# A transformer layer on one core: the front stage turns x as loaded, and the stream normalises the rows it needs again

## The chip, the cores and the metric

The kernel runs on one core of a Trainium2 chip. TensorE (PE) multiplies matrices; VectorE (DVE), ScalarE (ACT) and GpSimd (POOL) compute on tiles; SyncE (SP) issues the transfers between HBM and the on-chip memory. The metric is the device time of one execution in microseconds (us), median of several runs; lower is better.

## The reference

For x of 16 batches x 512 tokens x 256 channels (8192 rows):

```python
xn = (x - mean(x)) / sqrt(var(x) + 1e-5)             # per token
# attention on xn: 16 heads of 64, causal softmax, then Wo and a bias bo
attn = softmax(mask(q @ k.T / 8)) @ v ; attn = concat(attn) @ Wo + bo
# mixture of experts on xn: 16 experts, the best 2 of each token
gate = sigmoid(xn @ gate_w + gate_b); values, indices = top_k(gate, 2)
mlp(z, wg, wu, wd) = (silu(z @ wg) * (z @ wu)) @ wd   # inner width 128
out = x + attn + (xn + mlp(xn, shared) + sum_of_two(value * mlp(xn, expert)))
```

## The kernel before, in words

The program has two blocks, one after the other: an engine enters the second (`stream`) when all have left the first (`stage_a`).

**The front, `stage_a`, lines 70 to 335.** It walks over the 16 batches b. SyncE loads x (512 KB, `load_x`) into a ring of four buffers, stores the normalised rows to HBM (`store`) and between them loads the attention weights: six slices of 512 KB of Wq, Wk and Wv, then Wo (1024 KB) and the shared expert's weights (three times 128 KB). VectorE takes mean and variance (`moments`, L244 and L248), the reciprocal of the deviation (L253) and normalises into `xn` (L259). TensorE turns `xn` by eight transposes of 128x128 (L303), ScalarE copies the turned batch out of PSUM (L204), TensorE multiplies it by the gate weights (L312: two matmuls of 512 columns into 16 partitions), ScalarE copies these logits (L216), TensorE turns them back (L321: four transposes), VectorE adds the gate bias (L267). Each weight is split into a high half, rounded to the fp32r type by ScalarE (`split`, L209), and a low half, the remainder (`split` on VectorE, L273). Batch 0 leaves a turned copy for attention. TensorE's order is: transposes of b, logits of b-1, logits back of b-2.

**The stream, `stream`, from line 338.** It runs steps u from -3 to 131; step u handles pair of heads u % 8 of batch u // 8, with work of several neighbours in it: transposes of the probabilities of u (L723), scores of u+1 (L734), projections of u+2 (L696, L709), output projection of u-2 (L764), weighing of v (L748). VectorE drains scores (L1022), inverts sums (L1028), takes the low halves of k and q (L1033) and of the weighed values (L1044), adds projected output (`add_out`, L1058). GpSimd multiplies the probabilities by the inverses (`normalise`, L1351): first those of query tiles 3 and 1, later 2 and 0; TensorE transposes the first 24 and the last 16 blocks in that order. Steps 0 to 15 also rank the experts. Steps 15 to 46 scatter the normalised rows to a queue sorted by expert: SyncE loads rows back (`load_rows`), GpSimd issues four indirect transfers a step at the step's end (`scatter`, L1314). Even steps from 18 on also split one expert's weights on VectorE (L1187, `split_pack`). Steps 52 to 92 compute the experts. Once a batch, `load_normal` fetches the next batch's normalised rows; TensorE turns them in step 8b+3 (`turn`, L791) and GpSimd adds them to the output sum (`add_normal`, L1300).

The stream's first work on GpSimd is the low halves of Wo and of the shared weights (L1354, L1356), for which VectorE waits at step -1 (`late_split`).

The order is the code's: each engine runs its own program in order and waits on semaphores. No planner stands between.

Of the kernel before, what the change touches and what calls it, by code (L numbers as in the profile page):

```python
# [21 lines left out]
F32 = mybir.dt.float32  # L22
# [3 lines left out]
ALU = mybir.AluOpType  # L26
# [43 lines left out]
def stage_a(nc, ins, dram, keep):  # L70

    with ExitStack() as ctx:
# [9 lines left out]
        DEEP = 4  # L82
        ident = sb("ident", [P, P])
        x_in = [sb(f"x_in{r}", [P, QT, D]) for r in range(DEEP)]
        xn, turned = [], []
        for r in range(DEEP):
            at = nc.sbuf_base
            xn.append(sb(f"xn{r}", [P, QT, D]))
            turned.append(nc.alloc_sbuf_tensor_at(f"a_turned{r}", [P, QT, D], F32R, offset=at))
        xt = [sb(f"xt{r}", [P, KD, T]) for r in range(2)]  # L90
        stats = [sb(f"stats{r}", [P, QT, 6]) for r in range(2)]
        mean_var = [sb(f"mean_var{r}", [P, QT, 2]) for r in range(2)]
        std = [sb(f"std{r}", [P, QT]) for r in range(2)]
        rstd = [sb(f"rstd{r}", [P, QT]) for r in range(2)]
        gate_b = sb("gate_b", [P, E])
        gate_w = sb("gate_w", [P, KD, E])
        eps = sb("eps", [P, 1])
        staged = sb("staged", [P, 6 * H * DK])
        wo_in, shared_in = keep["wo_in"], keep["shared_in"]
        al, al_r = [], []  # L100
        for r in range(2):
            at = nc.sbuf_base
            al.append(sb(f"al{r}", [E, T]))
            al_r.append(nc.alloc_sbuf_tensor_at(f"a_al_r{r}", [E, T], F32R, offset=at))
# [3 lines left out]
        lb_ps = [pb(f"lb_ps{r}", [P, QT, P]) for r in range(2)]  # L108

        x_loaded = [sem(f"x_loaded{r}") for r in range(DEEP)]  # L110
        xn_stored = [sem(f"xn_stored{r}") for r in range(DEEP)]
# [3 lines left out]
        first_hi, first_lo = sem("first_hi"), sem("first_lo")  # L115
        lg_ready, al_done, lb_ready, lg_out = sem("lg_ready"), sem("al_done"), sem("lb_ready"), sem("lg_out")
# [10 lines left out]
        probs = keep["gates"]  # L127
# [12 lines left out]
        loads.append((wo_src, wo_in[:, :, :], [wo[:, hl, :, :] for hl in range(2)]))  # L140
        HERE = len(loads) - 1

        def staged_like(view, part):
            return view if len(part.shape) == 3 else view.rearrange("p (j h) d -> p j h d", h=2)

        with nc.Block() as block:  # L146
            @block.sync
            def _(sp):
                def load_x(b):
                    if b >= DEEP:  # L150
                        sp.wait_ge(xn_done, b - DEEP + 1)
                    sp.dma_start(x_in[b % DEEP][:, :, :], x_src[b]).then_inc(x_loaded[b % DEEP], DMA)

                def store(b):
                    sp.wait_ge(xn_done, b + 1)
                    sp.dma_start(dram["xn"][b], xn[b % DEEP][:, :, :]).then_inc(xn_stored[b % DEEP], DMA)
# [6 lines left out]
                for b in range(1, DEEP):  # L163
                    load_x(b)
# [1289 lines left out]
```

## Time and profile before

| what | value |
|---|---|
| median of 3 runs | 1892.37 us (1892.1 to 1893.67) |
| profiled execution, span from the first to the last instruction | 1890.5 us |
| TensorE busy | 1844.1 us, 98% |
| VectorE busy | 1399.4 us, 74% |
| ScalarE busy | 1228.5 us, 65% |
| GpSimd busy | 1003.3 us, 53% |
| front: first matmul of the stream starts at | 84.37 us |

The profile is of one execution. Busy time of TensorE counts overlapping matmuls once, so 98% does not say that it runs at its peak. A row of the timeline gives start, duration, engine, line, operation, tiles written and read, and in brackets the idle time before it with what ended it.

### The profile page before, as it was taken

Reading aid. Unit: us, or ns where it says so; the run is one execution under the profiler, and the core shown is the slowest. Engines: PE = TensorE matmul, PEld = TensorE weight load, DVE = VectorE, ACT = ScalarE, POOL = GpSimd, SP = SyncE. Lnnn points to the kernel's source line nnn. Section 1 sums busy time; section 2 is a strip of 40 time slices with the busy share of each in tenths; the row PEclk is TensorE's granted clock in tenths of the full one; section 3 lists DMA queues with packets and bytes.
Section 4 is the critical chain, followed back from the end, with each engine's and each line's share of the span. In section 5 each row is a group of like instructions: output and inputs, shape, how many; then the busy total and the mean of one; then the engine's idle time right before and its main releaser. Section 6 shows DMA issues by size and latency. Waiting matters only on the chain.

```text
span 1890.5 us, 53361 instructions
## 1 busy us (share of the span) xinstructions
PE 1844.1 (98%) x20422; PEld 1675.4 (89%) x20422; DVE 1399.4 (74%) x4092; ACT 1228.5 (65%) x3354; POOL 1003.3 (53%) x1506
## 2 busy tenths in 40 slices
PE   5899999999999999999999999999999999999998
PEld 2489899999999998999999999999999999998987
DVE  7688887777777776666766776676676788788886
ACT  4566666666676666666666666666666666666664
POOL 0144437786767763343343333433442767776774
PEclk9999999999999999999999999999999999999999
DMA  9645302434343422445455445446443132323222
GB/s 262 217 169 187 133 23 69 148 101 149 116 143 111 148 72 96 140 158 184 146 163 177 153 153 195 147 147 194 155 145 105 57 114 87 107 89 102 88 75 65
DMA packets 158603, 249.91 MB, mean 132 GB/s; under 512 B 27280, under 2 KB 112528, under 8 KB 158352
## 3 DMA queue, kind: packets, MB, share of 16 engines
q1 hardware_dynamic: 134688, 150.79, 24.2%
q0 software_dynamic: 23664, 95.70, 15.8%
q8 instruction: 166, 2.72, 0.6%
q14 instruction: 85, 0.70, 0.1%
HBM read 151.54 MB, written 94.90 MB: 130 GB/s over the span
## 4 chain that ended last, share of the span: by engine, by line
PE 93%; DMA 1%; DVE 0%; ACT 0%; POOL 0%; issue 0%; SPq 0%; POOLq 0%; DVEq 0%
PE d_bank L696 19%; PE d_bank L748 15%; PE d_bank L734 13%; PE d_bank L723 12%; PE d_bank L709 9%; PE d_bank L764 9%; PE d_bank L822 6%; PE d_bank L809 3%; PE d_bank L780 2%; PE d_bank L832 2%; DMA d_x<-queued_rows 1%; PE d_bank L769 1%; PE d_bank L791 1%; POOL d_probs L1351 0%; ACT d_probs L893 0%
## 5 line engine op out<-in xcount | busy, mean ns | idle before, releaser
L1351 POOL TENSOR_SCALAR d_probs<-d_probs,d_inverse 128x512 f32<-128x512 f32 (+3 forms) x1024 | 551.2, 553 | 689.6 <-DVE d_inverse L1028 689.3
L893 ACT ACTIVATE d_probs<-d_probs,d_bias 128x512 f32<-128x512 f32 (+3 forms) x1024 | 562.7, 552 | 154.2 <-DVE d_bias L1022 154.2
L1022 DVE CUSTOM_DVE_ANT_0 d_probs<-d_bank,mask 128x512 f32<-128x512 f32 (+3 forms) x1024 | 430.0, 485 | 1.5 <-PE d_bank L734 1.4
L696 PE MATMUL d_bank<-d_xnt,wqk_all 128*128 128x512 f32 x1536 | 404.4, 399 | 0.6 <-PEq L146 0.6
L696 PEld LDWEIGHTS d_bank<-d_xnt,wqk_all 128*128 128x128 f32 x1536 | 271.1, 188 | 51.2 <-issue 0.7
L748 PE MATMUL d_bank<-d_probs_t,d_v 128*64 128x128 f32 x5120 | 307.8, 275 | 0.1
L748 PEld LDWEIGHTS d_bank<-d_probs_t,d_v 128*64 128x64 f32 x5120 | 276.9, 137 | 16.8 <-issue 5.0
L734 PE MATMUL d_bank<-d_ks,d_qs 64*128 64x512 f32 (+3 forms) x3072 | 273.3, 323 | 4.7 <-issue 3.0
L734 PEld LDWEIGHTS d_bank<-d_ks,d_qs 64*128 64x128 f32 x3072 | 241.0, 186 | 21.0 <-issue 4.5
L723 PEld LDWEIGHTS d_bank<-ident_r,d_probs_moved 64*128 64x128 f32 x5120 | 221.0, 135 | 26.0 <-issue 26.0
L723 PE MATMUL d_bank<-ident_r,d_probs_moved 64*128 64x64 f32 x5120 | 235.4, 245 | 3.6 <-POOL d_probs L1351 3.5
L911 ACT ACTIVATE d_out_t<-d_bank 128x512 fp32r<-128x512 f32 x128 | 76.5, 597 | 232.2 <-PE d_bank L748 232.2
L886 ACT ACTIVATE d_probs_t<-d_bank 128x512 f32<-128x512 f32 (+1 forms) x384 | 188.3, 525 | 40.8 <-PE d_bank L723 24.4
L764 PEld LDWEIGHTS d_bank<-wo_all,d_out_t 128*128 128x128 f32 x1536 | 199.2, 188 | 12.3 <-issue 1.7
L1015 DVE COPY d_probs_t<-d_bank 128x512 f32<-128x512 f32 (+1 forms) x384 | 206.1, 592 | 1.0 <-PE d_bank L723 1.0
L764 PE MATMUL d_bank<-wo_all,d_out_t 128*128 128x256 f32 x1536 | 204.7, 279 | 1.5 <-DVE d_out_t L1044 1.5
L709 PEld LDWEIGHTS d_bank<-wv_all,d_xnt 128*128 128x128 f32 x1536 | 196.2, 188 | 10.8
L709 PE MATMUL d_bank<-wv_all,d_xnt 128*128 128x256 f32 x1536 | 198.1, 278 | 0.0
L893 ACT ACTIVATION_READ_ACCUMULATOR d_probs<-d_probs,d_bias 128x1 f32 x1024 | 193.5, 189 | 0.0
L1044 DVE TENSOR_TENSOR d_out_t<-d_bank,d_out_t 128x512 fp32r<-128x512 f32 x128 | 88.2, 689 | 108.6 <-ACT d_out_t L911 108.5
L1342 POOL DMA_INDIRECT d_rows<-routed_rows,slot x128 | 134.7, 1052 | 34.5 <-issue 34.4
L1314 POOL DMA_INDIRECT queued_rows<-d_rows,slot x128 | 129.6, 1012 | 34.9 <-issue 34.6
(126 smaller groups left out, 2162.9 us busy)
## 6 DMA issues: line engine op xcount, KB each, us to landing
queued_rows<-d_zeros SPq DMA_DIRECT2D x79, 256.0 KB, 2.4
d_x<-queued_rows SPq DMA_DIRECT2D x79, 256.0 KB, 3.9
routed_rows<-d_y SPq DMA_DIRECT2D x79, 256.0 KB, 2.8
expert_rows<-d_w SPq DMA_DIRECT2D x32, 384.0 KB, 3.1
a_x_in<-in_L_attn_x SPq DMA_DIRECT2D x16, 512.0 KB, 8.3
xn_rows<-a_xn SPq DMA_DIRECT2D x16, 512.0 KB, 4.9
d_normal<-xn_rows SPq DMA_DIRECT2D x32, 256.0 KB, 3.3
d_base<-in_L_attn_x SPq DMA_DIRECT2D x32, 256.0 KB
```

The source lines that it names most:

```text
L696: last = pe.matmul(to[:, :], wqk[:, n % PAIRS, "qk".index(kind), wa, k, :], xnt[n // PAIRS % 2][:, xb, k, :], start=first, stop=(k == KD - ...
L709: last = pe.matmul(to[:, t * 2 * P:(t + 1) * 2 * P], xnt[b % 2][:, xa, k, tok * P:(tok + 1) * P], wv[:, wb, k, cols], start=(k == 0 and (x ...
L723: last = pe.transpose(to[r][:, off:off + DK].bitcast(F32R), moved[half(r), i, h, j * P:(j + 1) * P], ident[half(r), half(r)])
L734: last = pe.matmul(to[h][:, at * P:at * P + cols], qs[r][qa][half(h), i * P:(i + 1) * P], ks[r][kb][half(h), 0:cols], start=(n == 0), stop ...
L748: last = pe.matmul(to[half(h), i * P:(i + 1) * P], v[u // 2 % 2][:, j, col:col + DK], probs_t[fill][:, h, at + j, :], start=(j == 0), stop ...
L764: last = pe.matmul(to[:, s * D:(s + 1) * D], out_t[g % 2][oa][:, j, cols], wo[:, wb, g % 4 * GROUP + j, :], start=(j == 0 and n == 0), sto ...
L886: act.activation(probs_t[fill][:, :, :, half(0)], bank(f"t{fill}", u)[:, 0:2 * slots * DK].rearrange("p (h j n) -> p h j n", h=2, n=DK), A ...
L893: act.activation(part, part, ACT.Exp, bias=bias[:, i, h:h + 1], scale=-1.0, accum_out=total[which][:, at % 4:at % 4 + 1]).then_inc(exp_don ...
L1015: dve.tensor_copy(probs_t[fill][:, :, :, half(1)], bank(f"t{fill}", u, 1)[:, 0:2 * slots * DK].rearrange("p (h j n) -> p h j n", h=2, n=DK ...
L1022: dve.tensor_tensor_reduce(out=probs[:, i, h, 0:cols], in0=bank(f"s{fill}", u, h)[:, at * P:at * P + cols], in1=mask[:, T - cols:T], scale ...
L1342: pool.indirect_dma_start(out=rows[m % 4 // 2][:, m % 2 * 2 + n, :], out_offset=None, in_=dram["routed"][:, :], in_offset=bass.IndirectOff ...
L1351: pool.tensor_scalar(part, part, inverse[which][:, at % 4:at % 4 + 1], 1.0, ALU.mult, ALU.mult).then_inc(norm_done, 1)
```

## The change

1. In the front the ring of x gets six buffers in place of four, and TensorE turns x as loaded (batch 0 alone is normalised first). The mean is taken out by the weights: `sum_weights` averages the gate weights over the channels, `centre` subtracts that, and the deviation is multiplied in when the logits are taken (`take_logits`, two VectorE instructions a batch).
2. The logits are made in four strips of 32 partitions, one for each 128 tokens: eight matmuls of 128 columns a batch in place of two of 512, one ScalarE copy of 128x128, one transpose back.
3. No normalised rows are stored. `moments` (mean and inverse deviation of every token) stay on chip. The stream loads x instead, and VectorE normalises it in place: `normalise_rows`, two instructions in each of the steps 15 to 46, between the low half of q and `add_out`, and `normalise_batch`, two instructions in step 8b+2 (same place) and two in step 8b+3 (ahead of the second inversion), for 15 batches. `scatter` waits for `rows_made`, `turn` and `add_normal` for `normal_made`. `load_normal` moves from the second half of step 8b+2 to its first half.
4. GpSimd makes the low halves of all but the Wq slices in the front; the two at the start of the stream and `late_split` are gone. The weights' high halves on ScalarE start two batches later.

SyncE in the front, around the weight slices of Wk and Wv. Before:

```order
L168 DMA a_staged<-in_L_attn_Wk 128x16x64
L152 DMA a_x_in<-in_L_attn_x 128x4x256
L156 DMA xn_rows<-a_xn 128x1024
L168 DMA a_staged<-in_L_attn_Wv 128x16x64
L152 DMA a_x_in<-in_L_attn_x 128x4x256
```

Now:

```order
L166 DMA a_staged<-in_L_attn_Wk 128x16x64
L155 DMA a_x_in<-in_L_attn_x 128x4x256
L166 DMA a_staged<-in_L_attn_Wv 128x16x64
L155 DMA a_x_in<-in_L_attn_x 128x4x256
L166 DMA a_staged<-in_L_attn_Wv 128x16x64
```

The store of a batch between two loads is gone.

VectorE in the front, one late batch with no weight split. Before:

```order
L244 BN_STATS a_stats<-a_x_in 128x6 x4
L248 BN_AGGR a_mean_var<-a_stats 128x2 x4
L253 RECIPROCAL a_rstd<-a_std 128x4
L259 TENSOR_SCALAR a_xn<-a_x_in,a_mean_var,a_rstd 128x256 x4
L267 TENSOR_TENSOR gates<-a_lb_ps,a_gate_b 128x64
```

Now:

```order
L247 BN_STATS a_stats<-a_x_in 128x6 x4
L251 BN_AGGR moments<-a_stats 128x2 x4
L256 RECIPROCAL moments<-a_std 128x4
L276 TENSOR_TENSOR gates<-a_lb_ps,moments 128x64
L280 TENSOR_TENSOR gates<-gates,a_gate_b 128x64
```

The four normalising instructions left; the logits take two in place of one.

VectorE in the stream at step 18, where one expert's weights are split (d_w from d_raw), a batch is prepared and rows are scattered. Before:

```order
L1028 RECIPROCAL d_inverse<-d_total 128x4
L1033 TENSOR_TENSOR d_qs<-d_bank,d_qs 128x512
L1058 TENSOR_TENSOR d_base<-d_bank,d_base 128x512
L1187 TENSOR_TENSOR d_w_1043<-d_raw_1046,d_w_1043 128x768
L1044 TENSOR_TENSOR d_out_t<-d_bank,d_out_t 128x512
```

Now:

```order
L1061 TENSOR_TENSOR d_qs<-d_bank,d_qs 128x512
L1086 TENSOR_SCALAR d_normal_in<-d_normal_in,moments 128x256 x2
L1079 TENSOR_SCALAR d_rows_1005<-d_rows_1005,moments 128x256 x2
L1100 TENSOR_TENSOR d_base<-d_bank,d_base 128x512
L1229 TENSOR_TENSOR d_w_1009<-d_raw_1012,d_w_1009 128x768
L1072 TENSOR_TENSOR d_out_t<-d_bank,d_out_t 128x512
```

Four normalising instructions stand between the low half of q and `add_out`; in most steps from 15 to 46 it is two.

The diff, cut to what is spoken of:

```diff
@@ stage_a, SyncE
                     if b >= DEEP:
-                        sp.wait_ge(xn_done, b - DEEP + 1)
+                        sp.wait_ge(stats_done, b - DEEP + 1)
+                        sp.wait_ge(xt_ready, (b - DEEP + 1) * KD)
...
-                for b in range(1, DEEP):
+                for b in range(1, 4):
                     load_x(b)
-                for b in range(B):
-                    store(b)
-                    if b < len(loads):
-                        sp.dma_start(loads[b][1], loads[b][0]).then_inc(stage_loaded[b], DMA)
-                    if b + DEEP < B:
-                        load_x(b + DEEP)
+                for n in range(B - 4):
+                    if n < len(loads):
+                        sp.dma_start(loads[n][1], loads[n][0]).then_inc(stage_loaded[n], DMA)
+                    load_x(n + 4)
...
@@ stage_a, GpSimd
+                for n in range(ON_VECTOR, len(loads)):
+                    view, parts = loads[n][1:]
+                    pool.wait_ge(stage_hi, n + 1)
+                    pool.tensor_tensor(parts[LO], staged_like(view, parts[HI]), parts[HI].bitcast(F32), ALU.subtract
+                                       ).then_inc(stage_used, 1)
...
@@ stage_a, ScalarE
-                    if 2 <= b < 2 + len(loads):
-                        split(b - 2)
+                    if 4 <= b < 4 + len(loads):
+                        split(b - 4)
...
@@ stage_a, TensorE
                     for k in range(KD):
-                        last = pe.matmul(lg_ps[b % 2][0:E, :], gate_w[:, k, :], xt[b % 2][:, k, :], start=(k == 0),
-                                         stop=(k == KD - 1))
+                        for q in range(QT):
+                            last = pe.matmul(lg_ps[b % 2][q * STRIP:(q + 1) * STRIP, 0:P], gate_c[:, k, :],
+                                             xt[b % 2][:, k, q * P:(q + 1) * P], start=(k == 0), stop=(k == KD - 1))
...
@@ stream, SyncE
-                        if k == 2 and 0 <= b < B - 1 and slot >= 2:
-                            load_normal(b + 1, slot - 2)
+                        if k == 2 and 0 <= b < B - 1 and slot < 2:
+                            load_normal(b + 1, slot)
...
@@ stream, VectorE
+                def normalise_rows(s, part):
+                    dve.wait_ge(rows_loaded[s % 2], (s // 2 + 1) * QT * DMA)
+                    for q in (part * 2, part * 2 + 1):
+                        col = s * QT + q
+                        dve.tensor_scalar(rows[s % 2][:, q, :], rows[s % 2][:, q, :], moments[:, col, 0:1],
+                                          moments[:, col, 1:2], ALU.subtract, ALU.mult).then_inc(rows_made, 1)
...
-                    if u == -1:
-                        dve.wait_ge(late_split, 2)
...
+                    if there("n0", u):
+                        normalise_batch((u + 5) // PAIRS, 1)
                     if ahead:
                         invert(20, u + 1)
                     if there("q", u):
                         split_projected("q", u)
+                    if there("n0", u + 1):
+                        normalise_batch((u + 6) // PAIRS, 0)
+                    if u in SCATTER_AT:
+                        normalise_rows(*SCATTER_AT[u])
...
@@ stream, GpSimd
-                    pool.wait_ge(rows_loaded[s % 2], (s // 2 + 1) * QT * DMA)
+                    pool.wait_ge(rows_made, s * QT + part * 2 + 2)
...
-                pool.tensor_tensor(wo[:, LO, :, :], keep["wo_in"][:, :, :], wo[:, HI, :, :].bitcast(F32), ALU.subtract
-                                   ).then_inc(late_split, 1)
-                pool.tensor_tensor(shared[:, LO, :], keep["shared_in"][:, :], shared[:, HI, :].bitcast(F32), ALU.subtract
-                                   ).then_inc(late_split, 1)
```

## Rows read from the trace of the kernel before

**Rows 1.** The page: shares of the chain that ended last, by engine.
```profile
PE 93%; DMA 1%; DVE 0%; ACT 0%; POOL 0%; issue 0%; SPq 0%; POOLq 0%; DVEq 0%
```

**Rows 2.** Stretches, core 0; after the engines: granted clock, DMA share, GB/s.
```profile
0.00:10.20 10.20, 0.00 (x0) 0.00 (x0) 3.20 (x13) 3.17 (x4) 1.42 (x9) 1.00 0.67 205
15.00:45.00 30.00, 23.41 (x99) 9.86 (x100) 26.09 (x91) 15.82 (x32) 0.00 (x0) 0.89 1.09 293
45.00:55.00 10.00, 6.59 (x24) 2.31 (x22) 6.59 (x19) 3.98 (x8) 0.00 (x0) 0.73 1.09 375
55.00:84.40 29.40, 25.62 (x130) 11.66 (x129) 21.19 (x91) 16.35 (x32) 0.00 (x0) 0.98 0.60 212
```

**Rows 3.** Timeline of VectorE: the first load's end, and one late batch.
```profile
4.81 1.41 DVE L244 BATCH_NORM_STATS2 a_stats<-a_x_in 128x6 f32<-128x256 f32 x4 [4.81 <-DMA a_x_in<-in_L_attn_x]
...
57.47 1.40 DVE L244 BATCH_NORM_STATS2 a_stats<-a_x_in 128x6 f32<-128x256 f32 x4
...
59.48 1.38 DVE L259 TENSOR_SCALAR a_xn<-a_x_in,a_mean_var,a_rstd 128x256 f32<-128x256 f32 x4
60.78 0.22 DVE L267 TENSOR_TENSOR gates<-a_lb_ps,a_gate_b 128x64 f32<-128x64 f32 x1
60.92 1.40 DVE L244 BATCH_NORM_STATS2 a_stats<-a_x_in 128x6 f32<-128x256 f32 x4
```

**Rows 4.** Timeline of TensorE: logits at either clock, a late batch, the stream's first.
```profile
52.08 3.60 PE L312 MATMUL a_lg_ps<-a_xt,a_gate_w 128*16 128x512 f32 x4
...
64.36 0.88 PE L303 MATMUL a_xt_ps<-ident_r,a_turned 128*128 128x128 f32 x8 [0.34 <-DVE a_xn L259]
65.17 1.89 PE L312 MATMUL a_lg_ps<-a_xt,a_gate_w 128*16 128x512 f32 x4
...
84.37 1.63 PE L696 MATMUL d_bank<-d_xnt,wqk_all 128*128 128x512 f32 x6 [0.59 <-PEq L146]
```

**Rows 5.** Groups of ScalarE in the first 84 us.
```profile
L204 ACT ACTIVATE a_xt<-a_xt_ps 128x512 f32<-128x512 f32 x32 | 17.3, 589 | 10.6 <-PE a_xt_ps L303 10.6
L216 ACT ACTIVATE a_al<-a_lg_ps 16x512 f32<-16x512 f32 x16 | 9.4, 587 | 23.0 <-PE a_lg_ps L312 23.0
L209 ACT ACTIVATE wo_all<-wo_in 128x2048 fp32r<-128x2048 f32 x1 | 1.9, 1897 | 0.0
```

**Rows 6.** Timeline of GpSimd: its first work in the stream.
```profile
84.44 4.66 POOL L1354 TENSOR_TENSOR wo_all<-wo_in,wo_all 128x2048 fp32r<-128x2048 f32 x1 [82.17 <-POOLq L146]
89.07 1.81 POOL L1356 TENSOR_TENSOR shared_all<-shared_in,shared_all 128x768 fp32r<-128x768 f32 x1
```

**Rows 7.** Timeline of the end of step 18 (331 to 338 us).
```profile
333.26 2.60 POOL L1351 TENSOR_SCALAR d_probs<-d_probs,d_inverse 128x384 f32<-128x384 f32 x4 [0.64 <-DVE d_inverse L1028]
333.36 2.40 PE L748 MATMUL d_bank<-d_probs_t,d_v 128*64 128x128 f32 x40
333.47 0.69 DVE L1033 TENSOR_TENSOR d_qs<-d_bank,d_qs 128x512 fp32r<-128x512 f32 x1 [0.30 <-ACT d_qs L899]
334.68 0.95 DVE L1187 TENSOR_TENSOR d_w<-d_raw,d_w 128x768 fp32r<-128x768 f32 x1
335.70 1.84 PE L723 MATMUL d_bank<-ident_r,d_probs_moved 64*128 64x64 f32 x40
336.03 1.06 POOL L1314 DMA_INDIRECT queued_rows<-d_rows,slot  x1 [0.16 <-issue]
336.44 0.69 DVE L1044 TENSOR_TENSOR d_out_t<-d_bank,d_out_t 128x512 fp32r<-128x512 f32 x1 [0.82 <-ACT d_out_t L911]
```

**Rows 8.** Waits from 100 us on: us in total, times, longest.
```profile
DVE d_inverse L1028 <- ACT d_probs L893: 132.5, 104, 1.8
...
PE d_bank L832 <- DMA d_x<-queued_rows: 4.6, 3, 2.7
...
PE d_bank L723 <- POOL d_probs L1351: 2.0, 2, 1.8
```

**Rows 9.** Transfers by line: KB of each, median us from issue to landing.
```profile
d_normal<-xn_rows SPq DMA_DIRECT2D x32, 256.0 KB, 3.3
```

More of the change, by code:

```diff
@@ L264, in take_logits @@
                     if b == 0:
-                        dve.wait_ge(const_loaded, 2 * DMA)
-                    dve.wait_ge(lb_ready, b + 1)
-                    dve.tensor_tensor(probs[:, b * QT:(b + 1) * QT, :], lb_ps[b % 2][:, :, 0:E],
-                                      gate_b[:, None, :].broadcast_to([P, QT, E]), ALU.add).then_inc(lg_out, 1)
+                        last.then_inc(lg_out, 1)
                 def split(n):
@@ L294, in _, with sum_weights @@
             def _(pe):
+                def sum_weights():
+                    for k in range(KD):
+                        last = pe.matmul(lb_ps[1][:, 0:E], even[:, :], gate_w[:, k, :], start=(k == 0), stop=(k == KD - 1))
+                    last.then_inc(summed, 1)
                 def transposes(b):
-                    pe.wait_ge(xn_done, b + 1)
+                    if b:
+                        pe.wait_ge(x_loaded[b % DEEP], (b // DEEP + 1) * DMA)
+                    else:
+                        pe.wait_ge(xn_done, 1)
                     if b >= 2:
@@ L319, in logits_back @@
                         pe.wait_ge(lg_out, b - 1)
-                    for q in range(QT):
-                        last = pe.transpose(lb_ps[b % 2][:, q, 0:E].bitcast(F32R), al_r[b % 2][:, q * P:(q + 1) * P],
-                                            keep["ident_r"][0:E, 0:E])
-                    last.then_inc(lb_ready, 1)
-                pe.wait_ge(made, 6)
+                    pe.transpose(lb_ps[b % 2][:, 0:P].bitcast(F32R), al_r[b % 2][:, :], keep["ident_r"][:, :]
+                                 ).then_inc(lb_ready, 1)
+                pe.wait_ge(made, 8)
                 pe.wait_ge(const_loaded, 2 * DMA)
+                sum_weights()
                 for b in range(B):
@@ L543, in load_normal @@
                 def load_normal(b, part):
-                    if b and part == 0:
+                    if part == 0:
                         if b > 1:
@@ L617, in _ @@
                 for part in range(2):
-                    load_normal(0, part)
-                for part in range(2):
                     load_base(0, part)
```

147 lines of the change are left out of this document (87 added, 60 removed).

## The prediction

> **What bounds the kernel now.** I read the chain that ended last first: 93% of it is TensorE [rows 1], so a microsecond is worth something only where TensorE waits or has less to do. The waits of TensorE from 100 us on come next: the two longest kinds are 4.6 us on rows fetched for the experts and 2.0 us on GpSimd's probabilities, in 1790 us [rows 8]. The stream is full; little can be won there and little room is needed for it. The front is the other case. It ends where the stream's first matmul starts, at 84.37 us [rows 4], and the table of stretches shows two limits in it [rows 2]. From 15 to 55 us the DMA share stands at 1.09, which is as high as it goes: transfers set the pace. From 55 on the share is 0.60, and a late batch takes VectorE 60.92 - 57.47 = 3.45 us without a gap [rows 3]: VectorE sets the pace. TensorE's 0.88 + 1.89 us for the same batch [rows 4] fit below that.
>
> **The front, transfers.** Removed are 16 stores of 512 KB; added is nothing, since the stream loads x where it loaded the stored rows. Prices: between 45 and 55 us, where long rows moved, 375 GB/s [rows 2] make 512 KB (0.524 MB) 1.40 us. Between 15 and 45 us, at 293 GB/s [rows 2], a batch moved a load, a store and a weight slice, 1.573 MB in 5.37 us; less two times 1.40, a slice costs 2.57 us. By 10.2 us 205 GB/s had brought 2.09 MB [rows 2], the first four loads. From there the queue need not wait any more, as six buffers let the loads run ahead of the engines and the slices wait for nothing. Loads 4 to 10 (7 x 1.40 = 9.8), six slices (15.4) and Wo (1 MB, 2.8) end at 10.2 + 28.0 = 38.2 us. For the completion I add 1.1, an estimate between nothing and the 3.4 by which the first batch's start, 4.81 [rows 3], exceeds its 1.40. Batch 10 is there at 39.3. Until then a batch comes every 4.0 us and no engine has that much to do; the rest, five loads and the shared weights (0.39 MB, 1.05 us), lands by 47.4, faster than VectorE takes it.
>
> **The front, engines.** VectorE loses four normalising instructions, 60.78 - 59.48 = 1.30 us a batch, and gains a second logits instruction of at most 0.22 [rows 3]: 2.15 to 2.4, I take 2.3. The statistics of batch 15 start at 39.3 + 5 x 2.3 = 50.8 and take some 1.7 of the 2.0 between 57.47 and 59.48 [rows 3]: 52.5. Then ScalarE has a deviation (I take 0.2, above nothing and below the 0.59 of a logits copy), batch 14 (17.3 / 16 = 1.08), its logits and batch 15 (1.08) [rows 5]. The logits copy falls from 512 columns to 128; between 0.2 and 0.59 I take 0.4: 55.3. TensorE's logits are 16 instructions of 128 columns in place of 4 of 512, the same columns. If strips ran one after another they would cost the 1.89 of now [rows 4]; four abreast 0.47. The nearest row is the weighing of v, two halves of 64 columns: 40 x 128 columns in 2.40 us [rows 7] is 2133 columns a microsecond against 2048 / 1.89 = 1084, so halves do overlap. I take the price of two abreast, 0.95: 56.2. The copy of these logits 0.4, one transpose back 0.2 (below the four before), and the 0.59 that TensorE waited ahead of the stream [rows 4] plus one more VectorE instruction of 0.22: 57.6. The front shrinks by 84.37 - 57.6 = 26.8 us. Ends: 52.8 if VectorE kept up with the last load, 62 if strips do not overlap and ScalarE falls behind.
>
> The Trainium skill, TensorEngine Tiling, section Tiling Modes, says that four 128x32 tiles work independently and in parallel; by that the logits take 0.47 and the front ends 0.5 us earlier. The trace agrees for two halves; no row here shows four.
>
> GpSimd's low halves move from where nothing waited for them long into the front: two instructions leave the stream's start (4.66 + 1.81 [rows 6], with VectorE's wait for them until 90.88). I count no gain there, as VectorE's next work there needs the first scores anyway. In the front GpSimd has four slices at half of 4.66, Wo and the shared weights: 15.8 us, and it was idle. The last two are late: ScalarE makes Wo's high half in its tenth round, after the statistics of batch 11 (43.3), a deviation, a batch, logits and 1.90 [rows 5]: 47. GpSimd ends at 47 + 4.66 + 1.81 = 53.5, 4 us ahead of the front's end; slowed as L1351 is in step 18, at the worst to 1.4 times, 56.1.
>
> **The stream.** VectorE gains 64 + 60 = 124 normalising instructions at 1.30 / 4 = 0.33 us [rows 3], 40 us in all. Their cover is its idle time. In a step with a pack split, VectorE idles 0.82 us before L1044 [rows 7]; two instructions (0.65) fit. In steps 18, 26, 34 and 42 four of them (1.3) make L1044 half a microsecond late, and the wait before the next step's second inversion, 132.5 / 104 = 1.27 us on the mean [rows 8], takes that up. The two of step 8b+3 stand ahead of that inversion, in the same idle time. Queued behind a scatter that now waits for VectorE are GpSimd's first probabilities of the next step. But the rows are ready at 333.47 + 0.69 + 1.3 = 335.5 in step 18, and GpSimd came to the scatter at 336.03 [rows 7]. GpSimd's slack is the one to watch: its last probabilities end at 333.26 + 2.60 = 335.86, and TensorE, starting at 335.70, asks for them after 24 of 40 transposes, at 336.8 [rows 7]: 0.94 us. The load of the next batch moves half a step forward and lands in 3.3 us [rows 9], while VectorE asks for it after the low half of q, late in the step. I charge 0.5 us for all this, between nothing and the 0.33 a piece of no cover at all (40).
>
> The clock may cost something at the seam. At 52.08 logits took 3.60 us where at 65.17 they took 1.89 [rows 4], and the stretch before 55 us had a granted clock of 0.73, a mix of the two levels [rows 2]: TensorE had waited for batches. Before, the last 29 us ran at 0.98 and the stream began at full speed (1.63 for six matmuls [rows 4]). Now TensorE has about 2 us of work in 2.3, and before that in 4. Three projections at the lower level would cost 5 us; nothing is the other end; I take 1.5.
>
> **Sum.** 1890.5 - 26.8 + 0.5 + 1.5 = 1865.7 us of span. The median of the runs, 1892.37, is 1.9 over the profiled span, so 1867.6. Its own range is 1862 to 1873.
>
> **Rivals.** First, strips one after another: TensorE then needs 0.88 + 1.89 + 0.2 = 3.0 us a batch, the six last batches 18 in place of 13.8, with the last logits 1 us longer: front end near 62, time 1872. For it: the columns are the same. Against it: the halves in rows 7.
>
> Second, GpSimd held by the new instructions. L1351's 2.60 us in step 18 stands beside a VectorE instruction on two tiles of on-chip memory (L1187, from 334.68) [rows 7]. If a normalising one holds it too, steps 18, 26, 34 and 42 push its end by up to 1.3 over a slack of 0.94, and other steps by 0.65, inside it; with the scatter's issue later as well, 2 to 3 us in all: 1870. The Trainium skill speaks for it. VectorE: DVE Perf Modes, section The perf-mode tier table, has fp32 tensor_scalar at twice the rate, and SBUF — State Buffer, section Who interferes with whom, has GpSimd fully blocked by VectorE in such a two-port mode. No row here has this instruction beside GpSimd at work.
>
> Third, slower than before: VectorE turns into the bound of the stream. The place is the chain from the low half of q over `add_out` and the drain of weighed values (L1044) to the next step's scores; the price is 0.65 us in each of some 62 places; it decides from 25 / 62 = 0.40 us lost per place on. All of it lost is 40 us: 1907. Against it: 132.5 us of VectorE idle in one wait alone, and TensorE's short waits [rows 8].
>
> Fourth, no change: the loads run no faster without the stores, or a wait that I don't see holds the front at a batch per 5 us: 1889 to 1892. Against it: the share of 1.09 with three transfers a batch, of which one goes.
>
> **Chances.** Forecast 0.74, strips 0.10, GpSimd held 0.08, slower 0.05, no change 0.03. The range takes in the first three and the lower clock at the seam at its full price: 1861 to 1877. Within 0.2% (3.8 us, about what a measurement can tell from no change) is the fourth case alone. Faster 0.92, same 0.03, slower 0.05.
>
> **What would show it.** The first matmul of the stream at 55 to 60 us. DMA share above 1 up to about 46 us, then a batch every 2.3 us on VectorE. Logits of a batch in 0.5 to 1.0 us. GpSimd's low half of the shared weights ending ahead of the front. In the stream, TensorE's wait for L1351's successor below 5 us in total, and as much time from the stream's start to its end as before (1806 us) within 5. I am wrong if the front ends after 63 us, if VectorE is busy without gaps in steps 15 to 46, or if the stream got longer by more than 5 us.

## The result, and the profile after

The changed kernel takes 1877.51 us (median of three runs, 1876.43 to 1878.57) against 1892.37: 0.9923 of the time before, with a 95% interval of 0.9906 to 0.994. It is faster by 14.9 us where 24.8 were forecast, and half a microsecond outside the range.

The profiled execution took 1876.43 us, its span:

```profile
span 1874.7 us, 53701 instructions
PE 1828.0 (98%) x20570; PEld 1682.1 (90%) x20570; DVE 1431.8 (76%) x4168; ACT 1222.2 (65%) x3354; POOL 1012.7 (54%) x1512
```

The forecast of the span was 1865.7, so 9.0 us are to be found. Three landmarks cut the execution in four. The first is the stream's first matmul, the end of the front. In the timeline of TensorE after the change (start, length, line, operation, tiles) it stands at 62.60, where [rows 4] had 84.37 and the forecast 57.6:

```profile
62.60 1.62 PE L724 MATMUL d_bank<-d_xnt,wqk_all 128*128 128x512 f32 x6 [0.83 <-PEq L148]
```

The others are the first transposes of probabilities in step 1 and in step 127, the last. Before:

```profile
110.21 1.83 PE L723 MATMUL d_bank<-ident_r,d_probs_moved 64*128 64x64 f32 x40
...
1873.53 1.41 PE L723 MATMUL d_bank<-ident_r,d_probs_moved 64*128 64x64 f32 x24 [0.22 <-POOL d_probs L1351]
```

After:

```profile
86.79 1.83 PE L751 MATMUL d_bank<-ident_r,d_probs_moved 64*128 64x64 f32 x40
...
1855.26 1.41 PE L751 MATMUL d_bank<-ident_r,d_probs_moved 64*128 64x64 f32 x24 [0.21 <-POOL d_probs L1398]
```

| part | before | forecast | after | off by |
|---|---|---|---|---|
| front | 84.37 | 57.6 | 62.60 | +5.0 |
| first matmul to step 1 | 25.84 | 27.34 | 24.19 | -3.15 |
| step 1 to step 127 | 1763.32 | 1763.82 | 1768.47 | +4.65 |
| step 127 to the end | 16.97 | 16.97 | 19.44 | +2.47 |

The front and the stream's long middle each cost some five microseconds more than forecast. The second and fourth part are TensorE's clock, and nearly cancel (-0.7). Before, the scores in step 0, which follow a wait for GpSimd's probabilities, ran in part at the lower level (24 matmuls in 3.19 us); after the change they did not (2.16 us):

```profile
99.93 3.19 PE L734 MATMUL d_bank<-d_ks,d_qs 64*128 64x512 f32 x24
```

```profile
78.03 2.16 PE L762 MATMUL d_bank<-d_ks,d_qs 64*128 64x512 f32 x24
```

In the fourth part it is the other way: the last weighing took 2.40 us before and 3.48 after.

**The front.** VectorE's timeline in the tail of the front, after the change: the statistics of batches 10, 14 and 15 (x4), and between them the two long instances of the second logits instruction, which adds the gate's bias.

```profile
39.29 1.40 DVE L247 BATCH_NORM_STATS2 a_stats<-a_x_in 128x6 f32<-128x256 f32 x4 [1.60 <-DMA a_x_in<-in_L_attn_x]
...
44.09 1.96 DVE L280 TENSOR_TENSOR gates<-gates,a_gate_b 128x64 f32<-128x64 f32 x1
...
47.98 3.91 DVE L280 TENSOR_TENSOR gates<-gates,a_gate_b 128x64 f32<-128x64 f32 x1
...
53.98 1.40 DVE L247 BATCH_NORM_STATS2 a_stats<-a_x_in 128x6 f32<-128x256 f32 x4
...
56.00 0.23 DVE L280 TENSOR_TENSOR gates<-gates,a_gate_b 128x64 f32<-128x64 f32 x1
56.14 1.40 DVE L247 BATCH_NORM_STATS2 a_stats<-a_x_in 128x6 f32<-128x256 f32 x4
```

Batch 10 is there at 39.29, where the forecast had 39.3. From 53.98 to 56.14 a batch takes 2.16 us, inside the forecast's 2.15 to 2.4. But batch 15 begins at 56.14 and not at 50.8. An addition that takes 0.23 us stood for 1.96 and for 3.91, 5.4 us too long in all. (Two earlier ones stood for 0.82 and 0.89, where VectorE waited for loads anyway.) GpSimd's timeline tells beside what:

```profile
43.60 2.37 POOL L191 TENSOR_TENSOR wv_all<-a_staged,wv_all 128x1024 fp32r<-128x1024 f32 x1 [2.16 <-ACT wv_all L214]
47.23 4.58 POOL L191 TENSOR_TENSOR wo_all<-wo_in,wo_all 128x2048 fp32r<-128x2048 f32 x1 [1.26 <-ACT wo_all L214]
51.77 1.82 POOL L194 TENSOR_TENSOR shared_all<-shared_in,shared_all 128x768 fp32r<-128x768 f32 x1
```

The two additions end at 46.05 and 51.89, the two low halves at 45.97 and 51.81. Each addition began after the low half and ended 0.08 us after it.

**The stream.** Of the 5.1 us that the middle lost, nearly all sits in ten steps: 0.93 in step 3, 0.34 to 0.46 in steps 11, 16, 19, 27, 35 and 43, and 0.50 to 0.59 in steps 99, 107 and 115 (table below). All but step 16 follow a step 8b+2. In those the two instructions for the next batch stand between the second inversion and the drain, with more of that step's work beside them: rows for the scatter in steps 18 to 42, routing in 2 and 10, the routed sums in the late ones. Step 16 follows step 15, where two instructions for the scatter's rows stand beside the last of the routing. In step 3 itself TensorE's `turn` also waited, 0.43 us, for the other two of the batch: VectorE had no idle time there to make them in. (Steps 52, 67 and 91 differ by +1.88, -1.42 and -0.60; together they come to -0.14.) VectorE's timeline at the end of step 18, and TensorE's first scores of step 19:

```profile
312.44 0.85 DVE L1086 TENSOR_SCALAR d_normal_in<-d_normal_in,moments 128x256 f32<-128x256 f32 x2
313.21 0.77 DVE L1079 TENSOR_SCALAR d_rows<-d_rows,moments 128x256 f32<-128x256 f32 x2
...
314.50 0.94 DVE L1229 TENSOR_TENSOR d_w<-d_raw,d_w 128x768 fp32r<-128x768 f32 x1
315.37 0.68 DVE L1072 TENSOR_TENSOR d_out_t<-d_bank,d_out_t 128x512 fp32r<-128x512 f32 x1
...
316.15 2.13 PE L762 MATMUL d_bank<-d_ks,d_qs 64*128 64x512 f32 x24 [0.26 <-issue]
```

L1072 drains the weighed values (L1044 in [rows 7]) and used to have 0.82 us of idle time ahead of it. Now it has none, and it ends at 316.05. The scores of the next step write the bank that it drains, and start 0.1 us later, after a gap of 0.26 us on TensorE. Before, the drain ended at 336.44 + 0.69 = 337.13 and the scores started without a gap:

```profile
337.36 2.13 PE L734 MATMUL d_bank<-d_ks,d_qs 64*128 64x512 f32 x24
```

### The profile page after: what moved, and what is told of

Same layout as the page of the kernel before. It is cut to its first block, busy times and chain, and to the rows that moved or that the text cites. A ratio compares the mean times of both kernels' runs of the same rounds, so it can differ in the third digit from the quotient of the medians.

```text
span 1874.7 us, 53701 instructions
## 1 busy us (share of the span) xinstructions
PE 1828.0 (98%) x20570; PEld 1682.1 (90%) x20570; DVE 1431.8 (76%) x4168; ACT 1222.2 (65%) x3354; POOL 1012.7 (54%) x1512
## 4 chain that ended last, share of the span: by engine, by line
PE 93%; DVE 1%; ACT 1%; issue 0%; POOL 0%; DMA 0%; POOLq 0%; SPq 0%; DVEq 0%
PE d_bank L724 19%; PE d_bank L776 16%; PE d_bank L762 13%; PE d_bank L751 12%; PE d_bank L792 9%; PE d_bank L737 9%; PE d_bank L850 6%; PE d_bank L837 3%; PE d_bank L808 2%; PE d_bank L860 2%; PE d_bank L797 1%; PE d_bank L819 1%; ACT d_probs L921 0%; DVE d_probs L1050 0%; POOL d_probs L1398 0%
## 5 line engine op out<-in xcount | busy, mean ns | idle before, releaser
L1398 POOL TENSOR_SCALAR d_probs<-d_probs,d_inverse 128x512 f32<-128x512 f32 (+3 forms) x1024 | 543.3, 545 | 686.5 <-DVE d_inverse L1056 686.0
L914 ACT ACTIVATE d_probs_t<-d_bank 128x512 f32<-128x512 f32 (+1 forms) x384 | 188.3, 525 | 41.1 <-PE d_bank L751 24.8
L1072 DVE TENSOR_TENSOR d_out_t<-d_bank,d_out_t 128x512 fp32r<-128x512 f32 x128 | 88.1, 689 | 87.9 <-ACT d_out_t L939 87.5
```

The lines of the kernel that those rows point to most:

```text
L914: act.activation(probs_t[fill][:, :, :, half(0)], bank(f"t{fill}", u)[:, 0:2 * slots * DK].rearrange("p (h j n) -> p h j n", h=2, n=DK), A ...
L1398: pool.tensor_scalar(part, part, inverse[which][:, at % 4:at % 4 + 1], 1.0, ALU.mult, ALU.mult).then_inc(norm_done, 1)
```

## The experiments

Those on the front come first, then those on the stream, then both together. "Front" is the start of the stream's first matmul. Ratios are to the kernel before. The edits are cut to their main lines.

**The logits in one pass.** The addition's two operands lie in on-chip memory; in the fused form one of them comes from PSUM. Edit, for every batch but the first:

```diff
-dve.tensor_tensor(gates[:, of(b), :], source, moments[:, of(b), 1:2].broadcast_to([P, QT, E]), ALU.mult)
-dve.tensor_tensor(gates[:, of(b), :], gates[:, of(b), :], gate_b[:, None, :].broadcast_to([P, QT, E]), ALU.add)
+for q in range(QT):
+    col = b * QT + q
+    dve.scalar_tensor_tensor(gates[:, col, :], lb_ps[b % 2][:, q * STRIP:q * STRIP + E],
+                             moments[:, col, 1:2], gate_b[:, :], ALU.mult, ALU.add)
```

> The changed kernel with one edit: VectorE takes the logits of batches 1 to 15 with four instructions (logits out of PSUM times inverse deviation plus bias), each with a single operand in on-chip memory, in place of two instructions, the second of which reads two tiles there. Theory P (VectorE's second logits instruction stands still until GpSimd's low half ends: 0.82, 0.89, 1.96 and 3.91 us where 0.23 is its own length): those stalls go, the front ends at 58 us in place of 62.6, the time is some 4.5 us below the changed kernel, 1873. Rival Q (VectorE waits there for something else, such as its own semaphore or the logits turned back): the stalls move to the new instructions, the front ends at 62 to 63, the time is 1877.5. Rival R (GpSimd at work slows any VectorE instruction): the statistics instructions beside GpSimd get longer than 1.41, the front ends at 60 to 62.

Measured: 1873.75 us (ratio 0.99, 0.9884 to 0.9917), front 58.75. VectorE beside the same low half of Wo, and TensorE:

```profile
49.12 0.63 DVE L277 SCALAR_TENSOR_TENSOR gates<-a_lb_ps,moments,a_gate_b 128x16 f32<-128x16 f32 x4
```

```profile
58.75 2.84 PE L724 MATMUL d_bank<-d_xnt,wqk_all 128*128 128x512 f32 x6 [1.12 <-PEq L148]
```

Four instructions take 0.63 us whatever GpSimd does. The front is 3.85 us shorter, though a batch now costs VectorE 2.33 us and not 2.16.

**The low halves as before.** Wo's and the shared weights' are made by GpSimd at the stream's start again, the slices' by VectorE:

```diff
-ON_VECTOR = KD
 HERE = len(loads) - 1
+ON_VECTOR = HERE
```

> The changed kernel with its fourth part undone: VectorE makes the low halves of all six slices in the front, GpSimd those of Wo and of the shared weights at the stream's start, with VectorE's wait for them. Theory P: the second logits instruction is 0.23 us every time, although nothing else of it is changed; VectorE gets four instructions of 1.22 us more, which fall in the stretch where transfers set the pace, so the front ends at 58 to 60 us and the stream is as long as in the changed kernel within 1 us. Rival Q: the instruction still stands still, the front ends at 62 or later. Rival that the move to GpSimd pays: the front ends 4.9 us later than in the changed kernel (four times 1.22), 67.

Measured: 1874.32 us in one run, front 59.18. No addition is longer than 0.23 us. So it is the pair that costs, the addition and the low half beside it; taking away either gives 3.4 to 3.9 us back. The move of the low halves to GpSimd, the fourth part of the change, thus made the kernel slower: without it, it takes 1874.32 us in place of 1877.51.

**Low halves in eighths.** GpSimd's instruction is cut, the work stays:

```diff
+for piece in range(8):
+    at = slice(piece * wide, (piece + 1) * wide)
+    last = pool.tensor_tensor(lo[:, at], source[:, at], hi[:, at], ALU.subtract)
```

> The changed kernel, but each of GpSimd's five low halves of slices and Wo is made by eight instructions of an eighth of the width; the shared weights' low half stays whole. If VectorE's second logits instruction stands until the GpSimd instruction that runs beside it has ended, it now stands for at most about 0.6 us (an eighth of 4.58, or of 2.37) except beside the shared weights (1.8), and the front ends at 58.5 to 60 us in place of 62.6: about 1874 us. If it is slowed for as long as GpSimd has such work, the stalls of 1.96 and 3.91 us stay within 0.5 and the front ends at 62 to 63: 1877 us.

Measured: 1873.35 us in one run, front 58.25. GpSimd's Wo and VectorE's additions beside it:

```profile
46.91 5.58 POOL L194 TENSOR_TENSOR wo_all<-wo_in,wo_all 128x256 fp32r<-128x256 f32 x8 [0.41 <-ACT wo_all L217]
...
48.71 0.39 DVE L283 TENSOR_TENSOR gates<-gates,a_gate_b 128x64 f32<-128x64 f32 x1
51.03 0.84 DVE L283 TENSOR_TENSOR gates<-gates,a_gate_b 128x64 f32<-128x64 f32 x1
```

GpSimd works a microsecond longer on Wo, and VectorE's stalls shrink from 3.91 to at most 0.84. An eighth takes 0.70 (5.58 / 8). The addition therefore waits for the end of an instruction, and is not slowed for as long as GpSimd has such work. The stall of 0.84 is above the 0.6 that was expected: this addition began at 51.03, as one eighth was ending (51.10), and stood until the end of the next one, at 51.79.

This is what the Trainium skill, SBUF — State Buffer, section Who interferes with whom, says: a VectorE instruction with two inputs in on-chip memory contends with a GpSimd instruction that reads there, and the order of issue decides which of the two is blocked. The trace agrees for the whole low halves, which had begun first: the additions end at 46.05 against 45.97, and 51.89 against 51.81. For the eighths it agrees less: the addition of 51.03 stood for a piece that began at 51.07. The prediction had cited this section for another pair of instructions.

**Strips undone.** Logits in four instructions of 512 columns, as before, with the four transposes back and the copy of 512 columns.

```diff
-pe.matmul(lg_ps[b % 2][q * STRIP:(q + 1) * STRIP, 0:P], gate_c[:, k, :], xt[b % 2][:, k, q * P:(q + 1) * P], ...)
+pe.matmul(lg_ps[b % 2][0:E, :], gate_c[:, k, 0:E], xt[b % 2][:, k, :], ...)
```

> The changed kernel with strips undone: two gate matmuls of 512 columns into 16 partitions, a copy of 16x512 and four transposes back, the weights still centred. Theory (VectorE and GpSimd set the front's end, TensorE only its last few microseconds): a batch's logits take 1.9 to 3.6 us in place of 0.65 to 1.08, the front ends 2 to 4 us later, 65 to 67. Rival (TensorE, at 1.2 GHz for half of the front, is as late as VectorE): the six last batches take 5 us each and the front ends at 72 or later. Rival (strips do nothing): the front ends within 0.5 us of 62.6.

Measured: 1882.23 us in one run, front 66.20. Two timelines of TensorE, at the higher clock: the logits of a batch in this kernel, and then in the changed one:

```profile
60.10 1.89 PE L340 MATMUL a_lg_ps<-a_xt,a_gate_c 128*16 128x512 f32 x4
```

```profile
57.31 1.08 PE L341 MATMUL a_lg_ps<-a_xt,a_gate_c 128*32 128x128 f32 x16
...
59.46 0.64 PE L341 MATMUL a_lg_ps<-a_xt,a_gate_c 128*32 128x128 f32 x16
```

Strips do run abreast: 0.64 us for what took 1.89, three times as fast. The row of 1.08 is the same work at the lower clock (granted 0.60 from 55 to 60 us). Strips save 3.6 us of front, although they leave TensorE at the lower level for longer: from 30 to 40 us the granted clock was 0.50 in the changed kernel, with TensorE busy for 6.84 us of the ten, and 1.00 here, where it was busy throughout.

**The stores back.** 16 stores of 512 KB of x as loaded, to rows that nothing reads:

```diff
+sp.wait_ge(x_loaded[b % DEEP], (b // DEEP + 1) * DMA)
+sp.dma_start(dram["x"][b], x_in[b % DEEP][:, :, :]).then_inc(x_stored[b % DEEP], DMA)
```

> The changed kernel with the 16 stores of 512 KB back in the front, of x as loaded and to rows that nothing reads. If the transfers' share of the gain comes from the stores (1.40 us each, as forecast), a batch comes every 5.4 us again while slices are moved: batch 10 lands near 49 us in place of 39.3, the last near 63, and the front ends at 68 to 73 us in place of 62.6: 1882 to 1887 us. If transfers were hidden anyway and VectorE alone set the pace, the front still ends at 62 to 64: 1877 us.

Measured: 1887.15 us in one run, front 74.98. A stretch of this kernel (as in [rows 2]), and VectorE's start of batch 10 with the longest addition:

```profile
45.00:55.00 10.00, 3.73 (x40) 2.75 (x42) 4.65 (x24) 4.01 (x10) 3.35 (x2) 0.50 1.08 369
```

```profile
51.52 1.41 DVE L258 BATCH_NORM_STATS2 a_stats<-a_x_in 128x6 f32<-128x256 f32 x4 [4.75 <-DMA a_x_in<-in_L_attn_x]
...
60.21 3.87 DVE L291 TENSOR_TENSOR gates<-gates,a_gate_b 128x64 f32<-128x64 f32 x1
```

The stores were worth 12.4 us: the share is at 1.08 again, and batch 10 comes at 51.5 in place of 39.3. The expected 68 to 73 missed by 2; it had left out the additions, which stand for 2.02 and 3.87 here too.

**The normalising instructions back in the front.** Four a batch, into a tile that nothing reads:

```diff
+dve.tensor_scalar(spare[:, q, :], x_in[b % DEEP][:, q, :], moments[:, col, 0:1], moments[:, col, 1:2], ALU.subtract, ALU.mult)
```

> The changed kernel with four normalising instructions a batch (128x256) back on VectorE in the front for batches 1 to 15, into a tile that nothing reads; the stream keeps its own. Up to batch 10 they lie beside the wait for transfers; the six batches from 10 on cost 1.30 each, 7.8 us: front end at 70 us. The second logits instruction then comes later and stands less beside GpSimd's low halves, which gives back up to 4: 66 to 70 us, 1881 to 1885 us. If GpSimd holds the normalising instructions too, beyond 70; if the front is paced by ScalarE or TensorE, 62 to 64.

Measured: 1890.69 us in one run, front 74.16, above the expected 66 to 70: the third branch. VectorE and GpSimd:

```profile
53.44 6.06 DVE L304 TENSOR_SCALAR a_spare<-a_x_in,moments 128x256 f32<-128x256 f32 x4
...
61.72 1.38 DVE L304 TENSOR_SCALAR a_spare<-a_x_in,moments 128x256 f32<-128x256 f32 x4
```

```profile
52.33 4.56 POOL L194 TENSOR_TENSOR wo_all<-wo_in,wo_all 128x2048 fp32r<-128x2048 f32 x1 [2.23 <-ACT wo_all L217]
56.81 1.89 POOL L197 TENSOR_TENSOR shared_all<-shared_in,shared_all 128x768 fp32r<-128x768 f32 x1
```

The instruction with one large operand in on-chip memory and two scalars is held as well: four take 1.38 us, and 6.06 beside two low halves. The first two of these four end at 57.04 and 58.85, each 0.15 us after a low half (56.89 and 58.70). The statistics (1.39 to 1.41) and the first logits instruction, which reads PSUM (0.19 to 0.23), were never held.

**The stream: normalising instructions on one column.** All 124 stay in place, but treat one column of 256, so the stream works on rows that are not normalised.

```diff
-dve.tensor_scalar(normal_in[:, q, :], normal_in[:, q, :], ...)
+dve.tensor_scalar(normal_in[:, q, 0:1], normal_in[:, q, 0:1], ...)
```

> The changed kernel with the 124 normalising instructions of the stream kept in their places, but on one column of 256 each (the rest of the rows stays as loaded, so the stream works on rows that are not normalised). Theory, they cost only where VectorE is late for the drain that the next step's scores wait for: the losses of 0.44 to 0.93 us in steps 3, 11, 19, 27, 35, 43, 99, 107 and 115 vanish, 4.7 us in all, and steps 52 to 92 stay: about 1872.5 us. Rival, VectorE's time is worth something in most steps: 124 x 0.35 = 43 us less at full price, at least 10: 1867 or less. Rival, the losses come from the half step by which loads and the scatter moved and not from the work: no change, 1877 us.

Measured: 1870.4 us in one run. Steps whose time from first transposes to first transposes differs from before, worked out from the timelines of TensorE as in the landmarks above (us longer than before):

| step | changed kernel | one column | two of four earlier |
|---|---|---|---|
| 3 | 0.93 | 0.00 | 0.63 |
| 11 | 0.46 | 0.07 | 0.62 |
| 16 | 0.34 | 0.00 | 0.34 |
| 19 | 0.45 | 0.00 | 0.00 |
| 27, 35, 43 (each) | 0.44 | 0.00 to 0.01 | 0.00 to 0.05 |
| 99 | 0.59 | 0.16 | -0.01 |
| 107, 115 (each) | 0.50, 0.51 | 0.27, 0.17 | 0.01, 0.00 |

From step 1 to step 127 this kernel takes 1763.3 us, as before the change, and 5.2 us less than the changed kernel. An instruction on one column still holds VectorE for 0.18 us in place of 0.41 (from one start to the next), so at full price the edit would have given 28 us and not the 43 that were expected of that rival. It gave 5.2: VectorE's time is nearly free except in those ten steps. The total is 2.1 us below the expected 1872.5; half of that is the stretch after step 127, 18.40 us here.

**Two of the four earlier.** In steps 8b+2 the two instructions for the next batch move ahead of the second inversion:

```diff
+                    if there("n0", u + 1):
+                        normalise_batch((u + 6) // PAIRS, 0)
                     if ahead:
                         invert(20, u + 1)
                     if there("q", u):
                         split_projected("q", u)
-                    if there("n0", u + 1):
-                        normalise_batch((u + 6) // PAIRS, 0)
```

> The changed kernel with one edit: the two normalising instructions of a batch in step 8b+2 stand ahead of VectorE's second inversion, where it idles 1.76 us, and not behind the low half of q. Theory S (in these steps VectorE's drain of the weighed values comes so late that the next step's scores wait for its bank, 0.45 us in some ten steps): the stream gets 4 us shorter than in the changed kernel, the scores in step 8b+3 start with no wait, the time is 1873 to 1874. Rival T (GpSimd, or the scatter's wait, holds these steps): no change, 1877.5, or longer by up to 0.8 us a step as the inversion comes later.

Measured: 1873.89 us (ratio 0.99, 0.9883 to 0.9916). VectorE and TensorE at the same place, the end of step 18:

```profile
312.96 1.21 DVE L1086 TENSOR_SCALAR d_normal_in<-d_normal_in,moments 128x256 f32<-128x256 f32 x2
314.80 0.18 DVE L1056 RECIPROCAL d_inverse<-d_total 128x4 f32<-128x4 f32 x1 [0.64 <-ACT d_probs L921]
...
318.25 0.69 DVE L1072 TENSOR_TENSOR d_out_t<-d_bank,d_out_t 128x512 fp32r<-128x512 f32 x1
...
319.18 2.12 PE L762 MATMUL d_bank<-d_ks,d_qs 64*128 64x512 f32 x24
```

Ahead of the inversion there was idle time to lie in, and 0.64 us of it are left. The drain ends at 318.94 and the scores follow at 319.18 without a gap. Seven steps lose nothing now (3.4 us); steps 3 and 11 still do, where this didn't help: in step 3 TensorE still waits 0.4 us for the other two instructions.

**Both together.** One pass and earlier instructions:

> The logits of a batch in one pass (one operand in on-chip memory besides PSUM) together with the two normalising instructions of step 8b+2 ahead of its second inversion. If the front's delay and the stream's delay are two separate losses, the gains add: the front ends at 58.7 us as with the one pass alone, and the losses of 0.44 to 0.6 us in steps 19, 27, 35, 43, 99, 107 and 115 (3.5 us) are gone: 1873.8 - 3.5 = 1870.3 us. If a front that ends earlier is paid back later (by TensorE's clock at the seam or elsewhere), the two together give no more than either alone: 1873 to 1874 us.

Measured: 1870.09 us (ratio 0.988, 0.9861 to 0.9899), front 58.58. The totals add: 3.8 and 3.6 us below the changed kernel alone, 7.4 together.

**The bias late.** As that, but the bias of batches 1 to 12 is added once, behind the last statistics, and only the last three batches take one pass:

```diff
+dve.tensor_tensor(gates[:, QT:(B - 3) * QT, :], gates[:, QT:(B - 3) * QT, :],
+                  gate_b[:, None, :].broadcast_to([P, (B - 4) * QT, E]), ALU.add)
```

> As the kernel with the earlier normalising instructions, and the gate's bias is added once for batches 1 to 12, after batch 15's statistics, in place of once a batch; the last three batches take their logits in one pass. If VectorE sets the front's pace from batch 11 on, a batch costs it about 2.0 us in place of the 2.33 of the one-pass form, and the front ends at about 57.5 us, 1.2 us earlier than with the one pass: 1869.2 us. If the landing of the last loads (49.2 us) or ScalarE and TensorE at its lower clock set the pace, the front still ends at 58.5 to 58.8: 1870.3 us. If this late instruction, which reads two operands in on-chip memory, meets a low half on GpSimd, it stands and the front ends at 60 or later.

Measured: 1868.11 us (median of five, ratio 0.9874, 0.9857 to 0.9892), front 57.41. It beats both kernels, the changed one by 9 us, and its front is near the forecast's 57.6. The late addition, for twelve batches, took 1.44 us, and the last logits' instructions followed it without a gap. Some 0.5 us of it look like the same wait again: GpSimd's low half of the shared weights ran until 54.36, and an addition of as many columns in the stream (L1229 above) takes 0.94. The lower clock at the stream's start (2.90) took some of the gain:

```profile
53.74 1.44 DVE L313 TENSOR_TENSOR gates<-gates,a_gate_b 128x768 f32<-128x768 f32 x1
```

```profile
57.41 2.90 PE L732 MATMUL d_bank<-d_xnt,wqk_all 128*128 128x512 f32 x6 [1.12 <-PEq L148]
```

**The changed kernel again.**

> The changed kernel once more, for its spread and for TensorE's clock. If the granted clock at the seam and in the last 17 us differs from one execution to the next, this profile shows another pair of levels than the first (first scores to step 1 in 24.2 or in 27.3 us from the first matmul; the last weighing and output in 2.40 or 3.5 us), with the rest of the stream alike within 0.2 us. If the change itself sets them, the same pair comes again: 24.2 us, and 3.48 us. The median stays at 1876.5 to 1878.5 us.

Measured: 1877.7 us (median of five, ratio 0.9922, 0.9908 to 0.9935). From the first matmul to step 1 it took 24.2 us again. The front ended at 64.30, 1.7 us later than in the first profile: batch 10 started at 40.49, and the additions stood for 1.73 and 4.14. The end was shorter than in the first profile, 18.17 us in place of 19.44; an output and the last weighing, in the first profile and in this one:

```profile
1859.60 2.93 PE L792 MATMUL d_bank<-wo_all,d_out_t 128*128 128x256 f32 x12
1862.46 3.48 PE L776 MATMUL d_bank<-d_probs_t,d_v 128*64 128x128 f32 x40
```

```profile
1861.38 2.84 PE L792 MATMUL d_bank<-wo_all,d_out_t 128*128 128x256 f32 x12
1864.14 2.40 PE L776 MATMUL d_bank<-d_probs_t,d_v 128*64 128x128 f32 x40
```

## Why the prediction was wrong, point by point

Of the 9.0 us between forecast and result, 5.0 are the front and 4.65 the middle of the stream: two steps failed, one in each. The clock terms at both ends of the stream make up the rest, -0.7.

- **Transfers: right in what the stores are worth** (12.4 us for them alone), and near in the sum. Batch 10 came at 39.29 against 39.3, but at 40.49 in the second profile, so the second decimal is luck. "The queue need not wait any more" did not hold: SyncE waited for VectorE's statistics ahead of six loads, 9.1 us in all. Nor was a DMA share of 1.09 "as high as it goes": from 15 to 45 us the changed kernel shows 1.13. The last load landed at 49.17 and not at 47.4; batch 11 waited for its load until 42.06, where the forecast's 2.3 us a batch put it at 41.6.
- **"Gains a second logits instruction of at most 0.22": the step that failed.** The 0.22 was read from a row in which nothing ran on GpSimd [rows 3], while the same change put 15.8 us of GpSimd's work beside that instruction. The prediction did follow GpSimd's low halves, to 53.5 us (measured 51.77 + 1.82 = 53.59), and asked only whether they would end in time and be slowed, not whom they hold. VectorE's last batch began 5.3 us late, and the front ended 5.0 us late. (Of this 5.4 are the stalls and 0.5 the load that batch 11 waited for; batches of 2.16 us in place of 2.3 gave 0.6 back.) With the pair broken up in any of three ways the front ends at 58.25 to 59.18.
- **Behind the last statistics: right in sum.** The front ends 6.5 us after batch 15's statistics begin, where the forecast had 6.8 (50.8 to 57.6). The terms were not all right: TensorE's logits were priced at 0.95, as two abreast; they took 1.08 at the lower clock and 0.64 at the higher.
- **"The wait before the next step's second inversion takes that up": failed.** The sum charged 0.5 us for the stream; it was 5.2. Half a microsecond of lateness was foreseen for the drain, but its next reader was taken to be VectorE's own later work. It is TensorE, whose scores of the next step need the bank at once: the reserve was 337.36 - 337.13 = 0.23 us. Only steps 18, 26, 34 and 42 were counted, whose successors lost 0.44 or 0.45 each; 2, 10, 98, 106 and 114 cost 0.46 to 0.93 as well, and 15 cost 0.34. The pair of instructions cost 0.77 to 0.85 us in place, not 0.65. And the two of step 8b+3 did not always find idle time: in step 3 TensorE waited 0.43 us for them.
- **The clock at the seam, 1.5: not in this kernel.** Its two profiles start the stream at the higher clock (1.62 for six matmuls) and need 24.2 us to step 1. But six of the ten other variants start it at the lower one: one pass, low halves as before, two earlier, both together, bias late, and the normalising instructions in the front (2.53 to 2.90 for six, 27.3 to 28.1 us to step 1, against 25.84 before). The size was right where it occurred, measured against the kernel before, which lost some time in the scores of step 0 (3.19); so did these six, and the changed kernel did not. What decides it stays open.
- **The last 17 us: not foreseen.** After a wait of 1.80 us for GpSimd, which both kernels have, the clock from 1858.4 to 1870.4 us was 0.74, a mix of its two levels; in the kernel with both edits it was 1.00 over the like stretch, and the weighing took 2.40. That kernel is the exception: from step 127 to the end it took 17.04 us, as the one profile before did (16.97), and the eleven other profiles of changed kernels took 18.2 to 19.6. The length varied between profiles of one kernel, and its cause stays open too.
- **The rivals.** Strips one after another: refuted, 0.64 us. GpSimd held by normalising instructions: not seen in the stream. Its 45 instructions on 128x384 probabilities beside a normalising one took 0.59 us on average, and 0.58 without one, and TensorE waited for its probabilities 3.4 us in three places of the whole stream (3.5 before). In the front, with the normalising instructions back, one slice took 2.72 us in place of 2.36. The holding that cost the changed kernel time is in the front, and in the other direction: GpSimd holds VectorE. VectorE as the bound of the stream: an eighth of its price (5.2 of 40 us), in the place that it named, the chain from the low half of q to the drain and the next scores.

By its own criteria the prediction had said that it would be wrong if the stream got longer by more than 5 us; it did, by 6.0 from first matmul to end (1806.1 to 1812.1).

## What to carry to other kernels

When work moves to an idle engine, price the instructions that will run beside it again, even those that the change hardly touches: here a 0.23 us addition took 3.91 because GpSimd had a 4.58 us instruction under way. Take one operand from PSUM, fuse, or cut the long instruction in pieces where both must run. And where an engine drains a bank, ask who writes that bank next and when: idle time ahead of the drain is worth nothing to added work unless that writer can wait as well, while the same work ahead of an earlier wait of the engine cost nothing in seven steps of ten.

## What the runs showed of the hardware that was not expected

- VectorE's addition with two operands in on-chip memory, and the normalising form with one operand and two scalars, stood until GpSimd's running two-operand instruction ended (up to 4.14 us for 0.23, and 3.60 for 0.40, the first of the four in the row of 6.06). GpSimd is not slowed by the addition: 2.36 or 2.37 us a slice in the changed kernel, 2.35 to 2.37 with the one pass; one slice took 2.72 beside the normalising form in the front. In the stream, beside GpSimd's short instructions on the probabilities, the normalising form is on average 0.49 us long in place of 0.41 alone (110 instructions beside GpSimd's, 14 alone).
- Cutting a GpSimd instruction in eight cost 1.0 us for Wo and for a slice alike (4.58 to 5.58, 2.36 to 3.36), 0.14 us for each piece more.
- The same kernel's last dozen microseconds differ by a microsecond between executions with TensorE's clock after a wait of 1.80 us, and so does the first matmul of the stream between near alike kernels (1.62 or 2.77). Step 52, whose first matmuls wait for the experts' rows, took from 0 to 3.5 us more than before. A difference of 1 to 2.5 us in a total, or of 1.7 in a front, was therefore not read as an edit's effect without the landmark and the rows that it moves.
